# Two-layer graph kernel: credits of the pair sums given ahead of strip 0, feature stores ahead of candidate fetches, gathers in lots of 14, 14, 14, 14 and 4 tiles

### Which function is being tuned?

```
h  = relu(layernorm(x))
XB = h @ B.T
x  = x + tanh([h, t] @ W1 + b1) @ W2 + b2 + adj @ XB - rowsum(adj) * XB
h  = relu(layernorm(x))
# second layer: 8 attention heads of 8 features, h @ W = feats
scores = leaky_relu(a_self[i] + a_neigh[j]) - 1e10 * (1 - adj[i, j])
x  = x + relu(softmax(scores) @ feats + bias)
```

### What does the change do?

The six counts by hand of `pair_done` and of `pair_used` move from behind strip 0 to ahead of it. On GpSimd the store of a strip's features moves ahead of the fetch of candidates; the wait for the last lot's gathers (`got`), needed before a store, moves with it. The lots become 14, 14, 14, 14 and 4 tiles (they were 12, 16, 16, 12 and 4). In the last lot four of the eight candidate fetches of strip 15 go ahead of the four gathers.

```diff
-WINDOWS = ((11, 0, 3), (12, 3, 7), (13, 7, 11), (14, 11, 14), (15, 14, 15))
+WINDOWS = ((11, 0, 14), (12, 14, 28), (13, 28, 42), (14, 42, 56), (15, 56, 60))
...
-            def fetch_candidates(s):
-                pool.wait_ge(cls_row_done, s + 1)
-                pool.sem_inc(pool_past, 1)
-                for k in range(TB):
+            def fetch_rows(k0, k1):
+                for k in range(k0, k1):
                     for g in range(CLS):
                         pool.indirect_dma_start(
                             out=cand[:, k, g * NB:(g + 1) * NB], out_offset=None, in_=classes,
                             in_offset=bass.IndirectOffsetOnAxis(ap=cls_row[:, k, g:g + 1], axis=0),
                         ).then_inc(cand_in, 16)
 
+            def fetch_candidates(s):
+                pool.wait_ge(cls_row_done, s + 1)
+                pool.sem_inc(pool_past, 1)
+                fetch_rows(0, TB)
+
             def gather(w, t0, t1):
+
+                pool.wait_ge(best_done, (t1 + TB - 1) // TB)
                 for t in range(t0, t1):
...
             with pool.Fori(1, n0) as s:
                 add_b2(s + 1)
+                store_agg(s - 1)
                 fetch_candidates(s)
-                store_agg(s - 1)
-            for w, (known, s0, s1) in enumerate(WINDOWS):
+            for w, (known, t0, t1) in enumerate(WINDOWS):
                 if known + 1 < S:
                     add_b2(known + 1)
+                if w:
+                    pool.wait_ge(got[w - 1], 16 * (WINDOWS[w - 1][2] - WINDOWS[w - 1][1]))
+                store_agg(known - 1)
                 if known < S - 1:
                     fetch_candidates(known)
-                if w:
-                    pool.wait_ge(got[w - 1], 16 * TB * (WINDOWS[w - 1][2] - WINDOWS[w - 1][1]))
-                store_agg(known - 1)
+                else:
+                    pool.wait_ge(cls_row_done, S)
+                    fetch_rows(0, TB // 2)
                 pool.wait_ge(agg_stored, 16 * known)
-                pool.wait_ge(best_done, s1)
-                gather(w, s0 * TB, s1 * TB)
-            fetch_candidates(S - 1)
-
+                gather(w, t0, t1)
+            fetch_rows(TB // 2, TB)
...
+            dve.sem_inc(pair_done, NPAIR)
             for g in range(NC + 1):
                 if g < NC:
                     centre(g)
...
             fold_maxima(0)
-            dve.sem_inc(pair_done, NPAIR)
             strip(1, first=True)
...
+            pe.sem_inc(pair_used, NPAIR)
             pe.wait_ge(pool_const, 3)
             for c in range(NC):
                 arrived(0, c)
...
             mlp_hidden(0)
-            pe.sem_inc(pair_used, NPAIR)
             with pe.Fori(1, S) as s:
```

More of the change, by code:

```diff
@@ L486, in _ @@
                 ).then_inc(late_in, 16)
-            pool.wait_ge(best_done, S)
             gather(len(WINDOWS), LATE, LATE + 2)
@@ L862, in _ @@
             dve.wait_ge(pool_const, 16)
-            for known, s0, s1 in WINDOWS:
-                dve.tensor_scalar(is_late[:, s0 * TB:s1 * TB], best[:, s0 * TB:s1 * TB], float(known * W), None, ALU.is_ge)\
+            for known, t0, t1 in WINDOWS:
+                dve.tensor_scalar(is_late[:, t0:t1], best[:, t0:t1], float(known * W), None, ALU.is_ge)\
                     .then_inc(late_chain, 1)
@@ L898, in _ @@
             for w in range(len(WINDOWS) - 1):
-                dve.wait_ge(got[w], 16 * TB * (WINDOWS[w][2] - WINDOWS[w][1]))
+                dve.wait_ge(got[w], 16 * (WINDOWS[w][2] - WINDOWS[w][1]))
             add_x1(0, EARLY)
```

### Where does the old version spend its time?

The page is one execution under the profiler, slowest core; times in us unless marked ns, Lnnn a source line. Parts: engine busy times, 40 slices in busy tenths (PEclk is TensorE's granted clock), DMA queues, the critical chain, the costliest instruction groups (busy, mean ns, idle before and its releaser), DMA issues.

```text
span 821.5 us, 13129 instructions
## 1 busy us (share of the span) xinstructions
PE 692.8 (84%) x4470; PEld 247.3 (30%) x4470; DVE 672.2 (82%) x1007; ACT 575.0 (70%) x347; POOL 389.2 (47%) x281
## 2 busy tenths in 40 slices
PE   4995999999999999999999999999999999781000
PEld 1231333333333333333333333333333323240000
DVE  4583699999999999999999999999999997875120
ACT  3794878687878787878888787879697878551000
POOL 7000270708070616253443425261678587787674
PEclk9997999999999999999999999999999999895555
DMA  8985999999999999999999999999999999721422
GB/s 327 417 325 232 420 409 390 381 427 375 424 379 428 369 427 377 428 376 428 379 428 377 421 380 419 388 411 405 392 424 407 425 379 422 265 107 29 126 34 20
DMA packets 34543, 287.01 MB, mean 349 GB/s; under 512 B 7456, under 2 KB 13968, under 8 KB 18016
## 3 DMA queue, kind: packets, MB, share of 16 engines
q1 hardware_dynamic: 23168, 275.00, 81.1%
q0 software_dynamic: 9056, 9.73, 4.5%
q10 hardware_dynamic: 2304, 2.10, 0.7%
HBM read 279.46 MB, written 7.34 MB: 349 GB/s over the span
## 4 chain that ended last, share of the span: by engine, by line
issue 24%; DVE 23%; POOL 19%; DMA 10%; ACT 4%; PE 2%; DVEq 1%; POOLq 0%; SPq 0%; ACTq 0%
POOL gathered L453 10%; DVE work L718 7%; POOL cand L446 7%; DMA ring<-in_adj_t 6%; DVE work L707 6%; ACT work L538 4%; DMA agg_dram<-agg 3%; DVE work L714 2%; DVE work L724 2%; POOL out L493 1%; PE acc L1008 1%; DVE idx_cls L743 1%; DVE top_cls L739 1%; DVE work L727 1%; DMA work<-agg_dram,late_from 0%
## 5 line engine op out<-in xcount | busy, mean ns | idle before, releaser
L538 ACT CAST work<-ring 128x4096 f16<-128x4096 f32 x128 | 459.2, 3605 | 110.9 <-DVE work L718 56.6
L1008 PE MATMUL acc<-ring,x_pb 128*64 128x512 f32 x2048 | 458.6, 599 | 25.1 <-DMA ring<-in_adj_t 24.8
L446 POOL DMA_INDIRECT cand<-in_adj,cls_row x128 | 229.6, 1794 | 329.0 <-DVE cls_row L748 270.5
L1008 PEld LDWEIGHTS acc<-ring,x_pb 128*64 128x64 f32 x2048 | 140.7, 137 | 331.1 <-issue 277.4
L718 DVE TENSOR_TENSOR work<-work 128x4096 f16<-128x4096 f16 x96 | 219.9, 2291 | 21.7 <-ACT work L538 21.6
L707 DVE TENSOR_TENSOR work<-ring 128x2048 f32<-128x2048 f32 x90 | 211.1, 2359 | 14.6 <-DMA ring<-in_adj_t 13.5
L453 POOL DMA_INDIRECT gathered<-agg_dram,best x64 | 92.0, 1437 | 42.5 <-DMA agg_dram<-agg 24.5
L1026 PE MATMUL row_sums<-work,ones_cols 128*32 128x512 f32 x720 | 91.3, 604 | 5.5 <-DVE work L707 5.5
L1016 PE MATMUL row_sums<-ring,ones_cols 128*32 128x512 f32 x608 | 74.6, 629 | 13.7 <-DMA ring<-in_adj_t 13.7
L433 POOL TENSOR_TENSOR x_tq<-x_tq,b_row 128x256 f32 (+1 forms) x16 | 23.3, 1456 | 42.7 <-DMA x_tq<-in_x 42.4
L759 DVE MAX8 top_cand<-cand 128x8 f32<-128x128 f32 x64 | 13.9, 280 | 34.3 <-DMA cand<-in_adj,cls_row 34.3
(11 more groups left out here) (139 smaller groups left out, 480.8 us busy)
## 6 DMA issues: line engine op xcount, KB each, us to landing
ring<-in_adj_t SPq DMA_DIRECT2D x128, 2048.0 KB, 12.8
agg_dram<-agg POOLq DMA_DIRECT2D x20, 128.0 KB, 7.6
x_tq<-in_x SPq DMA_DIRECT2D x1, 2048.0 KB, 16.2
cand<-in_adj,cls_row POOLq DMA_INDIRECT x128
raw_dram<-feat_stage ACTq DMA_DIRECT2D x16, 128.0 KB, 9.3
out<-gathered SPq DMA_DIRECT2D x1, 1792.0 KB
x_pb<-in_x SPq DMA_DIRECT2D x1, 1536.0 KB, 14.5
gathered<-agg_dram,best POOLq DMA_INDIRECT x64, 6.0
```

What stands on the lines that cost most here:

```text
L446: pool.indirect_dma_start(out=cand[:, k, g * NB:(g + 1) * NB], out_offset=None, in_=classes, in_offset=bass.IndirectOffsetOnAxis(ap=cls_ro ...
L538: act.copy(half_chunk[c % 2], slot(c)).then_inc(half_done, 1)
L1008: last = pe.matmul(acc[0][at:at + D, :], x_pb[:, c * CB + b, :], slot(c)[:, b * W:(b + 1) * W], start=(c == 0 and b < 2), stop=(c == NC - ...
```

### What were the times without the change?

| what | value |
|---|---|
| median of 3 runs | 823.39 us (821.93 to 823.69) |
| the profiled execution | 823.35 us, span 821.5 us |
| PE busy | 692.8 us (84%) |
| DVE busy | 672.2 us (82%) |
| ACT busy | 575.0 us (70%) |
| POOL busy | 389.2 us (47%) |
| HBM traffic | 349 GB/s over the span |

### What was expected?

Bound in two stages: TensorE and matrix transfers up to about 730 us, GpSimd's chain of waits from about 599 us to the end, its start set by the strips. 823.4 - 8 - 10 = 805 us, range 797 to 814 us.

### What happened to the run time?

The edit saved 2.8% of the run time.

The changed kernel takes 799.88 us (median of 4 runs, 799.18 to 801.29) against 823.3 us before (821.93 to 823.69): a ratio of 0.9721, 95% interval 0.9703 to 0.9738, so 23.4 us less. The profiled span falls from 821.5 to 798.2 us. The forecast was 805 us, 18 us less.

What follows compares the result with a forecast made beforehand.

Steps and rivals of the forecast that it cites:

- the loads of strip 1 waited for counts that VectorE gave only behind strip 0, and that giving them ahead brings all strips forward: Hand-over to strip 1: first loads left only at 69.30 us; given counts ahead, they wait only for free buffers.
- this is worth about 8 us: Hand-over to strip 1: TensorE stood 8.14 us, VectorE 7.45 us; all strips and GpSimd's start come about 8 us earlier.
- GpSimd, whose chain makes the end, loses its waits for the feature stores: GpSimd's tail: store waits of 7.34, 7.36, 6.39 and 1.71 us, 22.8 us together, are covered by eight candidate fetches.
- the wait for the last lot's gathers comes in their place, at some 13 us: GpSimd's tail: gather landings of 6.0 us become exposed, some 4 to 5 us at each of three lots, 13 us.
- ScalarE no longer waits so long for the last stores, off the path: ScalarE at the last stores: its wait gets shorter, but off the path; no size given.
- this leaves 10 us: GpSimd's tail: 22.8 us of store waits covered, 13 us of gather waits exposed, leaving 10 us.
- equal lots move little: GpSimd's lots: the number of issues stays the same, and making the lots equal moves little; no size given.
- The way to the slow side that was named: Strips give the early start back; exposed gather waits cost 8.5 us or more, 25.5 against 22.8, ending at 826 us; slower: 0.03.

### Why the prediction had the causes right and one size too small

**The main cause of the measured outcome** is two gaps that were closed, of about the same size. The transfers of the matrix no longer stand at the hand-over from strip 0 to strip 1, where they lost some 13 us, and GpSimd no longer waits for the feature stores in its last stretch, where waits of 26.2 us became 14.8 us. The kernel became 23.4 us faster (799.88 from 823.3 us). With the six counts alone given ahead it took 811.35 us, 12.4 us less than the 823.8 us of the kernel before that was run beside it; with GpSimd's new order and lots alone it took 811.47 us, 12.3 us less. In the profiled executions the two are 12.2 and 11.1 us, and together 23.3 us.

**That the loads of strip 1 waited for counts that VectorE gave only behind strip 0, and that giving them ahead brings all strips forward: right.** The first of these loads left at 48.23 instead of 69.30 us, TensorE's 8.14 us and VectorE's 7.45 us without work at the hand-over to strip 1 vanished, and the later strips kept the lead until GpSimd's last stretch began, 13.0 us earlier.

**That this is worth about 8 us: too small; it was 12 to 13 us.** This is the step that missed. It read the gap from the first idle time of TensorE. But a gap in a stream of transfers shows in an engine only in part at first: in the kernel before TensorE had 8.14 us without work ahead of the first chunk of strip 1, then took 8.78 us for the first two, which take it 7.09 us where it need not wait and its clock is not lowered, and then waited 0.98 us for the third. By the time that TensorE turned the running maxima of strip 0, which it does in strip 1, the lead of the changed kernel was 11.3 us (92.25 to 80.92 us): 8.4 us from the start of the products of strip 1 and 2.9 us from the way from there to the turn, 15.2 us before and 12.3 us after. By the next class search it was 12.4 us (141.19 to 128.81 us). The row of the DMA engines showed the larger gap directly: from about 57 to 70 us, some 13 us in lost slices, they moved next to nothing. That this is so near the lead is partly luck, as the changed kernel's transfers lose about 3 us of their own from 84 to 92 us. The lead follows the bytes moved ahead and not the first start of TensorE: with only one of the four held loads let go, TensorE started 7.9 us earlier, but the class search of strip 11 came only 3.8 us earlier and the kernel took 819.0 us (4.8 us less). By 110 us it had moved 1.55 MB more than the kernel before; with all counts early it was 4.73 MB and a lead of 12.3 us.

**Not the clock.** In the kernel before, TensorE stood from 68.9 to 77.05 us; from 72 to 80 us its granted clock was 0.50, the lower of its two levels, 1.2 GHz, and its first two chunks of strip 1 took 8.78 us together, where 3.65 us is the time of one at the higher level, 2.4 GHz. The Trainium skill, TensorE: Matmul & The Clock Gate, section "What's actually happening", says that an idle array is throttled to the lower clock and that activity releases it; the trace agrees. It cost nothing here: with nine matmuls on the side in the gap the clock stayed at 1.00, the two chunks took 3.65 us each, and the kernel took 823.94 us against 823.38 us, because TensorE then stood 1.20 us for the second chunk and 2.43 us for the third.

**That GpSimd, whose chain makes the end, loses its waits for the feature stores: right.** These were 24.5 us in five waits before and none after: eight candidate fetches, or four in the last lot, now lie between a store and the gathers that need it.

**That the wait for the last lot's gathers comes in their place, at some 13 us: right in the sum.** Ahead of four stores GpSimd now stood 2.92, 4.48, 5.60 and 1.84 us, of which the first three were forecast, 13.0 us together. That the sum was met is partly luck: 4 to 5 us were forecast at each, and one of the three lay there. A wait like the last one (1.74 us) stood ahead of the last store before, too.

**That ScalarE no longer waits so long for the last stores, off the path: half right.** Its 13.9 us behind a store (until 746.87 us before) are gone, and it makes the features of strip 14 at 716.82 us. But then it stood 23.2 us ahead of its next copy, at 740.47 us, for something that the profile only calls remote:

```profile
716.82 0.42 ACT L576 ACTIVATE agg<-agg_pre 128x256 f32<-128x256 f32 x1 [2.34 <-DVE agg_pre L813]
...
740.47 0.38 ACT L601 COPY acc_tq<-ps_acc 128x260 f32<-128x260 f32 x1 [23.23 <-remote]
```

TensorE had written what this copy reads by 719.5 us. What held it stays open; with GpSimd's order and lots alone changed it stood 22.5 us at the same place. VectorE stood 13.61 us for this copy. GpSimd had no idle time from it: its waits in this stretch are those for the gathers.

**That this leaves 10 us: right.** From the first fetch for strip 11 to the end GpSimd needed 238.7 us and not 249.0, 10.3 us less. Its waits for stores and gathers fell by 24.5 + 1.7 - 14.8 = 11.4 us, and the pauses of 0.3 us between its issues grew by 2.4 us in all, since some had lain within those waits; its busy time fell by 0.9 us.

**That equal lots move little: right.** With the old lots of 12, 16, 16, 12 and 4 tiles in the new order the ratio to before was 0.9698 (0.9674 to 0.9721), against 0.9721 (0.9703 to 0.9738) with the equal ones; a small cost of the equal ones is not ruled out.

**That the time ends at 805 us:** it ended at 799.9 us, inside the range of 797 to 814 us. The 5 us between are the mis-sized first term, 13.0 instead of 8 us. The way to the slow side that was named, strips that give the early start back and gathers that land very late, did not come: the lead stayed through strips of about 42.94 us each, and no exposed wait was over 5.60 us.

### What carries over to other kernels?

When a load waits for a count, size the gap by the transfers' own row (when they stood, how many bytes they were short) and by all the stalls over the next chunks, not by the first idle time of the engine that waits for them. Here the first idle time, 8.14 us, was two thirds of the 12.4 us that came back. A count that only says "nothing to wait for in the first round" can be given ahead of everything. On an engine that issues one thing after the other, put the independent issues between a store and its readers, and count the wait that this uncovers on the other side.

### What did the runs show of the hardware that was not expected?

A gather's issue on GpSimd can be held up by one long addition of VectorE. In the changed kernel's timeline the last gather of the lot of four tiles ran beside VectorE's add of two SBUF tiles of 3584 columns:

```profile
748.88 3.87 DVE L900 TENSOR_TENSOR gathered<-gathered,x_tq 128x3584 f32<-128x3584 f32 x1
749.16 4.42 POOL L458 DMA_INDIRECT gathered<-agg_dram,best  x1 [0.30 <-issue]
753.89 0.95 POOL L444 DMA_INDIRECT cand<-in_adj,cls_row  x1 [0.31 <-issue]
```

It took 4.42 us and ended 0.83 us after the add, where its neighbours took 0.95 us. In the kernel before, the same add stretched the first gather of this lot, which began later beside it, to 2.29 us, ending 0.85 us after it; in the changed kernel with the old lots it fell on a candidate fetch, which took 3.50 us and ended 0.83 us after it:

```profile
763.38 3.89 DVE L895 TENSOR_TENSOR gathered<-gathered,x_tq 128x3584 f32<-128x3584 f32 x1 [3.98 <-DMA gathered<-agg_dram,best]
...
765.83 2.29 POOL L453 DMA_INDIRECT gathered<-agg_dram,best  x1 [1.69 <-DMA agg_dram<-agg]
```
```profile
741.50 3.88 DVE L900 TENSOR_TENSOR gathered<-gathered,x_tq 128x3584 f32<-128x3584 f32 x1
...
742.71 3.50 POOL L444 DMA_INDIRECT cand<-in_adj,cls_row  x1 [0.30 <-issue]
```

So whenever the issue began, it ended 0.83 to 0.85 us after the add in these three traces, as if it were held until the add was done. Beyond the 0.95 us of its neighbours the gather took 3.5 us more in the changed kernel and 1.3 us more in the kernel before, both on the chain of the end. The Trainium skill, GPSIMD Engine Reference, section "Specifications", says that GpSimd shares its SBUF interfaces with VectorE and contends with instructions of two SBUF inputs; the three traces agree, in that the issue beside the add is the long one wherever the add falls; no run here left the add out.

Matmuls of 512 columns that all write the same half of the partitions took longer than those that alternate: the nine on the side, all in one half, took 7.94 us, 0.88 us each; the products of the strips, which alternate between two halves, take 3.65 us for eight, 0.46 us each; and the row sums, which go round four quarters, take 1.92 us for eight, 0.24 us each. The three also differ in the tiles that they read, and the row sums in their weights (32 columns, not 64), so that the place alone is the cause is not shown.

A late candidate fetch held the strips too. In the kernel before, VectorE stood 7.1 us in strip 15 for candidates that GpSimd had fetched late; in the changed kernel it did not stand there, and the class search of strip 14 came 18.8 us earlier (707.18 to 688.34 us), 5.8 us more than that of strip 11.
